# Graph kernel, last stage: the edge masks laid out with the chunks innermost, compared in bf16, and loaded by TensorE with a step

## The chip, the cores and the metric

The kernel runs on one core of one Trainium2 chip. The metric is the device time of one launch in microseconds (us). Lower is better.

## The reference

The reference is two layers of a graph network on 6250 nodes of 256 features with 100,000 edges, sorted by their destination. Only the second layer's graph part and what stands beside it matter here. In it every edge carries the message of its source node, weighted by a softmax over the edges that arrive at the same node:

```python
# sketch of L1_gnn: 4 heads of 64 features, edges e = (src, dst)
score[e] = leaky_relu(a_src[src[e]] + a_dst[dst[e]], 0.2)   # per head
alpha    = softmax of score over all edges with the same dst
out[n]   = sum over edges with dst == n of alpha[e] * (xn @ W)[src[e]]  + bias
x = x + elu(out) + L1_mix(xn)                                # L1_mix: a convolution part, in closed form
x = x + L1_ffn(layernorm(x))                                 # shared MLP, 4 experts, top 2 of them by a gate
```

## The kernel before

The nodes lie in T = 49 tiles of P = 128. The work of the last stage (function `layer1_outputs`) is done a tile at a time. To each tile belong CAP = 2304 edges, in STEPS = 18 chunks of 128: an edge stands on a partition, a chunk is a column. `g.e_dst` holds for every edge the number of its destination within the tile (0 to 127, or something outside it), as fp32, one column for each chunk; `g.node` holds 0 to 127 along the free axis on every partition.

For each tile VectorE builds the masks of all 18 chunks in one instruction (`build`, line 1979): `e_spreadh[edge, chunk, node]` is 1 where the edge goes to the node, in bf16, two buffers. They are used four times:

- `expand` (line 1849, ScalarE) copies them to fp32, `e_spread`.
- `turn_spread` (lines 2186 to 2194, TensorE) transposes them in three groups of six, st0 to st2, into `e_st`; ScalarE copies these to `e_spreadt` (line 1858). The mask is the operand that TensorE loads as weights, the identity streams.
- `pick` (line 2204, TensorE) loads each chunk's mask as weights and streams 13 bf16 columns of `e_runh`: it fetches each node's maximal score.
- `sums` (line 2221, TensorE) loads each chunk's fp32 mask as weights and streams the 260 fp32 columns of the weighted messages. Each of its 18 products is two load and matmul pairs in the trace, so 36 of each in a tile.

`fetch` (line 2212) loads `e_spreadt`, not the masks themselves.

The order on each engine is written out by hand. `turns` runs over turns, and in each turn over a list of steps, each for the tile that is so many turns late:

```python
DVE_ORDER = ("build@0 exponents@1 finish@2 scan@0 norm@3 tangent@1 scale@1 last_of_run@0 gate_1@3 sum_up@2 gate_2@3 "
             "node_max@0 gate_3@3 weigh@3 attend@0 outputs@3")
PE_ORDER = ("scores@0 residual@1 turn_run@0 st0@0 turned@3 st1@0 layer_1@3 st2@0 pick@0 sums@1 layer_2@3 "
            "lift0@-1 fetch@0 turn_weighed@3 outputs@3 turn_mixed@0 lift1@-1")
```

The names that the prediction uses, by engine. VectorE (DVE): `scan` (line 1987) waits for ScalarE's copy of the turned scores, `norm` (2090) for GpSimd's roots, `last_of_run` (1991 to 1996) makes `e_runh`, `weigh` (2142) waits for TensorE's `layer_2`, `attend` (2095 to 2104) ends with `e_mixed`. ScalarE (ACT): `copies0` and `copies1` (1891, 1892) evict what `lift0` and `lift1` made, `square2` (1897) squares it for the norm, then `expand` and `rows` (1853). TensorE (PE): `lift0` and `lift1` (2229, 2231) are the convolution part, `turned` (2257), `layer_1` (2265 to 2273) and `layer_2` (2279, 2281) the MLPs. GpSimd (POOL): `roots` (1828 to 1834) takes the norms to the power -1/2, and the gathers of messages (1819) stand before and behind it.

Of the kernel before, what the change touches and what calls it, by code (L numbers as in the profile page):

```python
# [19 lines left out]
BF16 = mybir.dt.bfloat16  # L20
ALU = mybir.AluOpType
# [3 lines left out]
P = 128  # L25
N = 6250
D = 256
T = (N + P - 1) // P
# [3 lines left out]
STEPS = 18  # L32
# [1642 lines left out]
def layer1_outputs(nc, g):  # L1675


    with ExitStack() as ctx:
        sb = lambda n, s, d=F32: ctx.enter_context(nc.sbuf_tensor(n, s, d))
# [3 lines left out]

        messages = sb("e_messages", [P, 3, STEPS, TBL])
        own = sb("e_own", [P, 4, TBL])
        spread, spread_h, spread_t = sb("e_spread", [P, STEPS, P]), sb("e_spreadh", [P, 2, STEPS, P], BF16), sb("e_spreadt", [P, STEPS, P], BF16)
        ident_h = sb("e_identh", [P, P], BF16)
        score, first = sb("e_score", [P, 2, STEPS, 4]), sb("e_first4", [P, STEPS, 4])
        rows_t, run = sb("e_rowst", [S4, 2 * P]), sb("e_run", [S4, P])
        run_last, rest = sb("e_runlast", [P, STEPS, 4]), sb("e_rest", [P, STEPS, 4])  # L1690
        run_h = sb("e_runh", [P, STEPS, 13], BF16)
# [37 lines left out]
        st_ps = bank("e_st", BF16)  # L1729
        row_ps, fetch_ps, agg_ps, m_ps, f_ps = bank("e_rowps"), bank("e_fetchps"), bank("e_aggps"), [bank("e_m0"), bank("e_m1")], [bank("e_f0"), bank("e_f1")]  # L1730
# [7 lines left out]
        s = {n: sem("e_" + n) for n in names}  # L1738
# [8 lines left out]
        def uses(t, n):  # L1747

            return 16 * (t // n + 1)
# [213 lines left out]
        def _(dve):  # L1963
# [6 lines left out]
            def wide(x, n):  # L1970
                return x.unsqueeze(2).broadcast_to([P, x.shape[1], n])

            def edges(x, t):
                return x[:, t * STEPS:(t + 1) * STEPS]

            def build(t):
                if t >= 2:
                    dve.wait_ge(s["expanded"], t - 1)
                dve.tensor_tensor(spread_h[:, t % 2, :, :], g.node[:, :].unsqueeze(1).broadcast_to([P, STEPS, P]), wide(edges(g.e_dst, t), P), ALU.is_equal).then_inc(s["spread_ready"], 1)
                dve.tensor_copy(first[:, :, :], wide(edges(g.e_first, t), 4))  # L1980
                dve.wait_ge(messages_in[t % 3], STEPS * uses(t, 3))
                dve.tensor_copy(score[:, t % 2, :, :], messages[:, t % 3, :, D:D + 4]).then_inc(s["scores_ready"], 1)
# [163 lines left out]
            def outputs(t):  # L2146
                dve.wait_ge(s["expert_done"], t + 1)
                if t >= 2:
                    dve.wait_ge(result_out[t % 2], 16 * (t // 2))
                dve.tensor_tensor(result[:, t % 2, :], rows(t), f_ps[1][:, 0:D], ALU.add).then_inc(s["result_ready"], 1)  # L2150

            dve.memset(gate[:, :], -1.0)
            dve.memset(weight[:, 4:5], 1.0)
            dve.memset(root_in[:, :, :], 1.0)
            dve.memset(tiny[:, :], 1e-15)
# [17 lines left out]
            dve.drain()  # L2173
            dve.sem_inc(s["bn_ready"], 1)
            turns({"build": build, "scan": scan, "last_of_run": last_of_run, "node_max": node_max, "exponents": exponents, "scale": scale, "finish": finish,
                   "tangent": tangent, "sum_up": sum_up, "norm": norm, "attend": attend, "gate_1": gate_1, "gate_2": gate_2, "gate_3": gate_3,
                   "weigh": weigh, "outputs": outputs}, DVE_ORDER)

        @block.tensor
        def _(pe):  # L2180
# [6 lines left out]
            def turn_spread(r):  # L2187
                def part(t):
                    pe.wait_ge(s["spread_ready"], t + 1)
                    pe.wait_ge(s["st_copied"], t * 3 + r)  # L2190
                    for j in range(6):
                        last = pe.transpose(st_ps[:, j * P:(j + 1) * P], spread_h[:, t % 2, r * 6 + j, :], ident_h[:, :])  # L2192
                    last.then_inc(s["st_done"], 1)
                return part

# [4 lines left out]
            def pick(t):  # L2200
                pe.wait_ge(s["spread_ready"], t + 1)
                pe.wait_ge(s["runh_ready"], t + 1)
                for j in range(STEPS):
                    last = pe.matmul(row_ps[:, j * 13:(j + 1) * 13], spread_h[:, t % 2, j, :], run_h[:, j, :], start=True, stop=True)  # L2204
                last.then_inc(s["picked_done"], 1)

            def fetch(t):
# [7 lines left out]
            def sums(t):  # L2215
                pe.wait_ge(s["agg_ready"], t)
                pe.wait_ge(s["expanded"], t + 1)
                for half in range(2):
                    pe.wait_ge(s["scaled"], t * 2 + half + 1)
                    for j in range(half * HALF, half * HALF + HALF):  # L2220
                        last = pe.matmul(agg_ps[:, 0:D + 4], spread[:, j, :], messages[:, t % 3, j, 0:D + 4], start=j == 0, stop=j == STEPS - 1)  # L2221
                last.then_inc(s["agg_done"], 1)

            def lift(r):
# [68 lines left out]
            def outputs(t):  # L2293
# [4 lines left out]
                for c in range(2):  # L2298
                    last = pe.matmul(f_ps[1][:, 0:D], hid_x2t[:, c, :], x_w3[:, c, :], start=False, stop=c == 1)
                last.then_inc(s["expert_done"], 1)  # L2300
            pe.wait_ge(s["weights"], LOADS)
            turns({"scores": scores, "st0": turn_spread(0), "st1": turn_spread(1), "st2": turn_spread(2), "turn_run": turn_run, "pick": pick, "fetch": fetch,
                   "sums": sums, "lift0": lift(0), "lift1": lift(1), "turn_mixed": turn_mixed, "residual": residual, "turned": turned, "layer_1": layer_1, "layer_2": layer_2,
                   "turn_weighed": turn_weighed, "outputs": outputs}, PE_ORDER)

# [11 lines left out]
def build(nc, g):  # L2317
    with ExitStack() as ctx:
# [42 lines left out]
        g.clear_semaphores(nc)  # L2361
        layer1_edges_of_any_order(nc, g)
        layer1_outputs(nc, g)


# [41 lines left out]
```

## Time and profile before

| | |
|---|---|
| time, median of 3 runs | 4195.46 us (4192.41 to 4197.46) |
| the profiled execution | 4195.51 us, span 4193.8 us |
| mean granted TensorE clock | 0.866 of full speed, 0.81 from 2540 to 4100 us |
| last stage | from about 2364 us to the end |
| one turn of it | 35.34 us in most turns, up to 36.4 |
| busy in the span | TensorE 77%, its weight loads 66%, VectorE 61%, ScalarE 41%, GpSimd 53% |

The profile is of one execution. Busy shares are means over stages with different limits; for this change only the last stage counts, and in it the order of one turn. In rows of the trace PE is a matmul and PEld is the weight load that goes with it; an entry "x18" is eighteen instructions merged, from the start of the first to the end of the last.

### The profile page before, as it was taken

Reading aid. Unit: us, or ns where it says so; the run is one execution under the profiler, and the core shown is the slowest. Engines: PE = TensorE matmul, PEld = TensorE weight load, DVE = VectorE, ACT = ScalarE, POOL = GpSimd, SP = SyncE. Lnnn points to the kernel's source line nnn. Section 1 sums busy time; section 2 is a strip of 40 time slices with the busy share of each in tenths; the row PEclk is TensorE's granted clock in tenths of the full one; section 3 lists DMA queues with packets and bytes.
Section 4 is the critical chain, followed back from the end, with each engine's and each line's share of the span. In section 5 each row is a group of like instructions: output and inputs, shape, how many; then the busy total and the mean of one; then the engine's idle time right before and its main releaser. Section 6 shows DMA issues by size and latency. Waiting matters only on the chain. (4 is left out here: it accounts for less than half of the span.)

```text
span 4193.8 us, 60524 instructions
## 1 busy us (share of the span) xinstructions
PE 3220.7 (77%) x18623; PEld 2774.6 (66%) x18623; DVE 2568.7 (61%) x7144; ACT 1727.7 (41%) x4514; POOL 2238.8 (53%) x2269
## 2 busy tenths in 40 slices
PE   0269979889888778999468457777778877778877
PEld 0147668778777667888457446666666666666665
DVE  6445455656666561000576468877878888778775
ACT  0035534444444232333123245555555555555553
POOL 2167777777777402222440276666666666666660
PEclk9989989999999869999789768888887888888777
DMA  4153344444444316777344533333333333333330
GB/s 137 46 185 100 109 120 129 126 130 124 126 128 134 84 52 210 232 234 229 108 142 131 145 96 92 93 94 94 93 94 94 93 91 94 94 91 93 92 88 13
DMA packets 320777, 488.39 MB, mean 116 GB/s; under 512 B 55600, under 2 KB 242187, under 8 KB 320459
## 3 DMA queue, kind: packets, MB, share of 16 engines
q0 software_dynamic: 94752, 264.28, 22.7%
q1 hardware_dynamic: 225707, 220.27, 16.5%
q8 instruction: 151, 2.47, 0.3%
q14 instruction: 167, 1.37, 0.1%
HBM read 398.73 MB, written 85.63 MB: 115 GB/s over the span
## 5 line engine op out<-in xcount | busy, mean ns | idle before, releaser
L1819 POOL DMA_INDIRECT e_messages<-att_table,e_src x882 | 986.9, 1119 | 293.0 <-issue 293.0
L761 POOL DMA_INDIRECT b_messages<-sup_table,e_src x882 | 891.2, 1010 | 275.0 <-issue 267.7
L962 PE MATMUL b_agg<-b_messages,b_spread 128*128 128x256 f32 x1764 | 433.1, 396 | 84.0 <-DMA b_messages<-sup_table,e_src 84.0
L962 PEld LDWEIGHTS b_agg<-b_messages,b_spread 128*128 128x128 f32 x1764 | 336.3, 198 | 136.0 <-issue 90.2
L2221 PE MATMUL e_aggps<-e_messages,e_spread 128*128 128x260 f32 x1764 | 402.7, 387 | 0.0
L2221 PEld LDWEIGHTS e_aggps<-e_messages,e_spread 128*128 128x128 f32 x1764 | 334.1, 192 | 49.8
L1330 POOL DMA_INDIRECT d_rows<-xe_table,slot_token x112 | 105.8, 945 | 410.3 <-PE d_turn L1370 260.4
L772 ACT ACTIVATE b_spread<-b_mask,e_weight 128x128 f32<-128x128 bf16 x882 | 267.4, 391 | 126.2 <-PE b_agg L962 124.4
L1359 DVE TENSOR_TENSOR d_y<-d_down,d_w 128x512 f32<-128x512 f32 x56 | 38.8, 692 | 388.1 <-PE d_down L1391 388.1
L2047 DVE TENSOR_TENSOR e_messages<-e_messages,e_ex 128x2304 f32<-128x2304 f32 x98 | 251.5, 2566 | 0.0
L1391 PE MATMUL d_down<-d_w,d_hidden 128*128 128x256 f32 x896 | 202.5, 379 | 0.0
L1041 PEld LDWEIGHTS b_q<-b_h1t,b_w 128*128 128x128 f32 x1568 | 195.8, 203 | 3.9
L806 ACT ACTIVATE b_hidden<-b_q,b_b 128x128 f32<-128x128 f32 x392 | 112.1, 368 | 206.4 <-PE b_q L1041 206.4
L1041 PE MATMUL b_q<-b_h1t,b_w 128*128 128x128 f32 x1568 | 194.4, 285 | 0.0
L1828 POOL TENSOR_SCALAR e_bounded<-e_rootin 128x4 f32<-128x4 f32 x52 | 13.8, 264 | 330.4 <-ACT e_squares L1897 278.4
L1023 PE MATMUL b_down<-b_w,b_hidden 128*128 128x256 f32 x784 | 182.3, 386 | 1.6 <-ACT b_hidden L806 1.6
L1391 PEld LDWEIGHTS d_down<-d_w,d_hidden 128*128 128x128 f32 x896 | 166.0, 190 | 20.3
L2242 PE MATMUL e_f<-ident,e_mixed 128*128 128x128 f32 x196 | 50.0, 404 | 156.6 <-DVE e_mixed L2104 156.6
L2095 DVE RECIPROCAL e_divisor<-e_divisor 128x512 f32<-128x512 f32 x49 | 164.0, 3347 | 0.4
L1023 PEld LDWEIGHTS b_down<-b_w,b_hidden 128*128 128x128 f32 x784 | 144.9, 190 | 25.3 <-ACT b_hidden L806 2.2
L2273 PE MATMUL e_f<-e_xft,e_xw 128*128 128x128 f32 x784 | 156.9, 385 | 0.0
L2273 PEld LDWEIGHTS e_f<-e_xft,e_xw 128*128 128x128 f32 x784 | 155.7, 303 | 0.0
(442 smaller groups left out, 7499.0 us busy)
## 6 DMA issues: line engine op xcount, KB each, us to landing
d_w<-L_ffn_down SPq DMA_DIRECT2D x56, 640.0 KB, 5.3
d_w<-L_ffn_up SPq DMA_DIRECT2D x56, 514.0 KB, 4.2
conv<-c_conv SPq DMA_DIRECT2D x49, 384.0 KB, 2.8
e_conv<-conv SPq DMA_DIRECT2D x49, 384.0 KB, 3.6
y_table<-d_y SPq DMA_DIRECT2D x56, 256.0 KB, 2.2
b_messages<-sup_table,e_src POOLq DMA_INDIRECT x882, 2.8
e_messages<-att_table,e_src POOLq DMA_INDIRECT x882
att_table<-c_table SPq DMA_DIRECT2D x49, 134.0 KB, 2.0
```

Source lines behind the costliest of these rows:

```text
L761: pool.indirect_dma_start(messages[:, q % MSG, j, :], None, g.sup_table[:, :], bass.IndirectOffsetOnAxis(ap=g.e_src[:, e:e + 1], axis=0)). ...
L772: last = act.activation(spread[:, q % SPR, j, :], mask[:, q % MSK, j, :], ACT.Copy, scale=g.e_weight[:, e:e + 1])
L806: last = act.activation(hidden[:, o, :], up_ps[u][:, c * P:(c + 1) * P], ACT.Relu, bias=b_1[:, o:o + 1])
L962: last = pe.matmul(agg_ps[t % 2][:, 0:D], spread[:, q % SPR, c % HALF, :], messages[:, q % MSG, c % HALF, :], start=j == 0, stop=j == STEP ...
L1023: pe.matmul(down_ps[:, 0:D], hidden[:, o, :], w_2[:, o, :], start=o == 0, stop=False)
L1041: last = pe.matmul(up_ps[u][:, (o % 4) * P:(o % 4 + 1) * P], w_1[:, c, o * P:(o + 1) * P], h1_t[:, c, :], start=c == 0, stop=c == 1)
L1391: last = pe.matmul(down_ps[i % 2][:, r * D:(r + 1) * D], hidden[:, i % 2, c, r * P:(r + 1) * P], w_2[:, i % WB, c * D:(c + 1) * D], start= ...
L1819: pool.indirect_dma_start(messages[:, t % 3, j, :], None, g.att_table[:, :], bass.IndirectOffsetOnAxis(ap=g.e_src[:, t * STEPS + j:t * STE ...
L2047: dve.tensor_tensor(features, features, e.rearrange("p (j h) -> p j h", h=4).unsqueeze(3).broadcast_to([P, HALF, 4, 64]), ALU.mult)
L2095: dve.reciprocal(divisor[:, :, :], divisor[:, :, :])
L2221: last = pe.matmul(agg_ps[:, 0:D + 4], spread[:, j, :], messages[:, t % 3, j, 0:D + 4], start=j == 0, stop=j == STEPS - 1)
L2273: last = pe.matmul(f_ps[0][:, e * P:(e + 1) * P], x_w1[:, e, c, :], xf_t[:, c, :], start=c == 0, stop=c == 1)
```

## The change

The masks are stored as `[edge, node, chunk]` in place of `[edge, chunk, node]`, in bf16 and in fp32. The comparison takes both inputs in bf16: a table `e_nodesteps` with every node number repeated for the 18 chunks, and `e_dsth`, a bf16 copy of `g.e_dst`; both are made once, ahead of the first turn, by two new VectorE instructions. In the comparison all three patterns run over 18 adjacent chunks innermost. One chunk's mask is then no longer 128 adjacent elements: TensorE loads it with a step of 18 elements, 36 bytes in bf16 and 72 bytes in fp32. The transposed masks `e_spreadt` keep their layout. The order of the steps on all engines is the same as before.

```diff
-        spread, spread_h, spread_t = sb("e_spread", [P, STEPS, P]), sb("e_spreadh", [P, 2, STEPS, P], BF16), sb("e_spreadt", [P, STEPS, P], BF16)
+        spread, spread_h, spread_t = sb("e_spread", [P, P, STEPS]), sb("e_spreadh", [P, 2, P, STEPS], BF16), sb("e_spreadt", [P, STEPS, P], BF16)
+        node_steps, dst_h = sb("e_nodesteps", [P, P, STEPS], BF16), sb("e_dsth", [P, T * STEPS], BF16)
...
-                dve.tensor_tensor(spread_h[:, t % 2, :, :], g.node[:, :].unsqueeze(1).broadcast_to([P, STEPS, P]), wide(edges(g.e_dst, t), P), ALU.is_equal).then_inc(s["spread_ready"], 1)
+                dve.tensor_tensor(spread_h[:, t % 2, :, :], node_steps[:, :, :], edges(dst_h, t).unsqueeze(1).broadcast_to([P, P, STEPS]), ALU.is_equal).then_inc(s["spread_ready"], 1)
...
             dve.memset(gate[:, :], -1.0)
+            dve.tensor_copy(node_steps[:, :, :], g.node[:, :].unsqueeze(2).broadcast_to([P, P, STEPS]))
+            dve.tensor_copy(dst_h[:, :], g.e_dst[:, :])
...
-                        last = pe.transpose(st_ps[:, j * P:(j + 1) * P], spread_h[:, t % 2, r * 6 + j, :], ident_h[:, :])
+                        last = pe.transpose(st_ps[:, j * P:(j + 1) * P], spread_h[:, t % 2, :, r * 6 + j], ident_h[:, :])
...
-                    last = pe.matmul(row_ps[:, j * 13:(j + 1) * 13], spread_h[:, t % 2, j, :], run_h[:, j, :], start=True, stop=True)
+                    last = pe.matmul(row_ps[:, j * 13:(j + 1) * 13], spread_h[:, t % 2, :, j], run_h[:, j, :], start=True, stop=True)
...
-                        last = pe.matmul(agg_ps[:, 0:D + 4], spread[:, j, :], messages[:, t % 3, j, 0:D + 4], start=j == 0, stop=j == STEPS - 1)
+                        last = pe.matmul(agg_ps[:, 0:D + 4], spread[:, :, j], messages[:, t % 3, j, 0:D + 4], start=j == 0, stop=j == STEPS - 1)
```

## Rows read from the trace of the kernel before

**Rows 1.** Waits of VectorE, 2500 to 4050 us: line, releaser, total us, times, longest
```profile
DVE e_run L1987 <- ACT e_rowst L1853: 72.3, 44, 2.0
DVE e_xf L2090 <- POOLq L1834: 50.2, 44, 4.8
DVE e_hidx L2142 <- PE e_f L2281: 21.4, 37, 1.2
```

**Rows 2.** Timeline, end of a turn: start us, length us, instruction [idle before <-releaser]
```profile
2991.89 0.69 DVE L2104 TENSOR_TENSOR e_mixed<-e_mixed,e_divisor 128x512 f32<-128x512 f32 x1
...
2992.63 1.12 PE L2242 MATMUL e_f<-ident,e_mixed 128*128 128x128 f32 x4 [3.24 <-DVE e_mixed L2104]
2992.82 2.55 DVE L1979 TENSOR_TENSOR e_spreadh<-node,e_dst 128x2304 bf16<-128x2304 f32 x1
...
2993.60 0.48 ACT L1892 COPY e_cat<-e_m 128x384 f32<-128x384 f32 x1
...
2994.89 1.49 PE L2231 MATMUL e_m<-e_wpw,e_conv 128*128 128x128 f32 x6
...
2997.42 1.49 ACT L1897 ACTIVATE e_squares<-e_cat 128x1536 bf16<-128x1536 f32 x1
...
2998.90 2.10 ACT L1849 CAST e_spread<-e_spreadh 128x2304 f32<-128x2304 bf16 x1
2999.09 0.24 POOL L1828 TENSOR_SCALAR e_bounded<-e_rootin 128x4 f32<-128x4 f32 x1 [5.69 <-ACT e_squares L1897]
...
3001.29 0.42 DVE L1987 TENSOR_TENSOR_SCAN e_run<-e_rowst 72x128 f32<-72x128 f32 x1 [1.70 <-ACT e_rowst L1853]
...
3002.75 0.41 DVE L2090 TENSOR_SCALAR e_xf<-e_xrows,e_mv,e_root 128x256 f32<-128x256 f32 x1 [1.03 <-POOLq L1834]
```

**Rows 3.** Timeline, middle of a turn
```profile
2975.11 0.27 DVE L1672 CAST e_runh<-e_rest 128x72 bf16<-128x72 f32 x1
...
2975.53 0.53 PEld L2204 LDWEIGHTS e_rowps<-e_runh,e_spreadh 128*128 128x128 bf16 x18
2975.56 0.60 PE L2204 MATMUL e_rowps<-e_runh,e_spreadh 128*128 128x13 bf16 x18
...
2985.47 0.42 DVE L2142 TENSOR_TENSOR e_hidx<-e_f,e_xb 128x256 f32<-128x256 f32 x1 [0.40 <-PE e_f L2281]
...
3001.89 0.50 PE L2192 MATMUL e_st<-e_identh,e_spreadh 128*128 128x128 bf16 x6
...
3011.36 8.14 PE L2221 MATMUL e_aggps<-e_messages,e_spread 128*128 128x260 f32 x36
...
3019.67 0.97 PEld L2281 LDWEIGHTS e_f<-e_xw,e_hidx 128*128 128x128 f32 x8
```

**Rows 4.** Groups of instructions, whole span: count | busy us, mean ns
```profile
L1979 DVE TENSOR_TENSOR e_spreadh<-node,e_dst 128x2304 bf16<-128x2304 f32 x49 | 125.1, 2552 | 0.1
L833 DVE TENSOR_TENSOR b_mask<-node,e_dst 128x1152 bf16<-128x1152 f32 x98 | 130.2, 1352 | 4.2 <-ACT b_spread L772 4.1
```

**Rows 5.** Groups of VectorE, 1530 to 1540 us
```profile
L1218 DVE TENSOR_TENSOR r_part<-r_places,r_oh 128x392 f32<-128x392 f32 x2 | 1.1, 564 | 0.1
...
L1212 DVE TENSOR_TENSOR r_places<-r_rank,r_running 128x392 f32<-128x392 f32 x1 | 0.8, 812 | 0.1
```

**Rows 6.** Line 2204 alone: duration ns min/median/max
```profile
L2204 PEld LDWEIGHTS e_rowps<-e_runh,e_spreadh x882: 95/96/151, 2409.9 to 4113.2; 128*128 128x128 bf16 x177
L2204 PE MATMUL e_rowps<-e_runh,e_spreadh x882: 168/168/220, 2410.0 to 4113.2; 128*128 128x13 bf16 x177
```

**Rows 7.** Stretches: us, busy (count) of PE, PEld, DVE, ACT, POOL, granted clock, DMA share, GB/s
```profile
2975.00:2985.00 10.00, 10.00 (x72) 8.89 (x72) 7.39 (x40) 5.26 (x17) 7.57 (x9) 0.98 0.41 111
...
2993.00:2997.00 4.00, 3.52 (x16) 3.03 (x15) 3.70 (x8) 2.10 (x7) 0.40 (x1) 0.50 0.26 81
```

**Rows 8.** Timeline, start of the last stage, and a `lift` group at the high clock
```profile
2386.99 0.17 DVE L2158 TENSOR_TENSOR e_bnt<-bn_mv 128x6 f32<-128x6 f32 x1 [20.97 <-DMA e_wpw<-L_mix_w_pw]
...
2985.61 0.83 PE L2231 MATMUL e_m<-e_wpw,e_conv 128*128 128x128 f32 x6
```

## The prediction

> **What bounds the kernel now.** I read the waits of VectorE over the steady part of the last stage first, because VectorE is the engine that the change relieves. In that window it waits in three places only, and in nearly every turn [rows 1]: before `scan` for ScalarE (72.3 us in 44 turns, 1.64 each), before `norm` for GpSimd's roots (50.2 us, 1.14 each), before `weigh` for TensorE (21.4 us, in 37 of the 44). Then I read the timeline of one turn backwards from the first two, to see what they hang on [rows 2]. `attend` ends on VectorE at 2992.58. From there the work goes over other engines: ScalarE squares the result and copies out `lift0` (ends 2994.08), TensorE does `lift1` (matmuls end at 2996.38), ScalarE copies that, squares it (2997.42, 1.49 us) and expands the masks (2998.90, 2.10 us); GpSimd starts the roots when the square is there (2999.09); `scan` starts at 3001.29 and `norm` at 3002.75. The build of the masks runs from 2992.82 to 2995.37, beside this chain and not in it. The expansion reads the masks 3.5 us after they are ready, since it stands behind the square in ScalarE's order.
>
> The other half of a turn goes from `norm` to `weigh` [rows 3]. VectorE finishes `e_runh` at 2975.38, TensorE starts `pick` at 2975.53, and `sums` and `layer_2` follow without a gap, until `weigh` at 2985.47, for which VectorE has waited 0.40 us. So in this half TensorE's chain `pick`, `sums`, `layer_2` ends last in 37 turns of 44, by 0.58 us on average [rows 1], and what is added to it is added to the turn.
>
> **The change, part by part.**
>
> *The comparison on VectorE.* It takes 2552 ns for 2304 elements, 49 times [rows 4]. No row has a two-input VectorE instruction with all operands in bf16 that is large, so I bound it: not faster at all, 2552 ns; or two elements in the time of one, which is what 1152 elements cost, 1352 ns [rows 4]. I take 1352, as all three operands are 16 bit wide and run over adjacent elements. It saves 1.20 us a turn, 49 x 1.20 = 59 us of VectorE's busy time. On the path it is worth nothing: `scan` would be ready 1.2 us earlier and would wait 1.70 + 1.20 = 2.90 us in place of 1.70, as nothing in the chain over ScalarE, TensorE and GpSimd starts earlier [rows 2]. The cover is that chain; only if it were over 2.7 us shorter (1.70 + 1.03) would VectorE's own work set the turn, and then the build would count in full. The steps behind the build that also come earlier (`exponents`, `finish`) feed ScalarE steps that stand behind `expand`.
>
> The page "VectorE: DVE Perf Modes" of the Trainium skill (The perf-mode tier table) says that a `tensor_tensor` runs at two elements per cycle when all of its operands are bf16 in SBUF; it gives 1224 ns for 2048 elements. No row of this trace shows that mode, and since the build is off the path the sum is the same with or without the rule.
>
> *The two new instructions.* One writes 2304 elements, one 882. At one element per ns, as the build, that is under 2.6 + 1.1 us, once. VectorE waits 20.97 us for weights to land right behind them [rows 8], so they cost nothing; without that cover they would cost 3.7 us once.
>
> *The expansion on ScalarE.* It reads and writes the same 2304 elements, still adjacent in both. 2.10 us as before.
>
> *Loads with a step, the price of a step.* No row shows TensorE loading weights with a step. The nearest is VectorE [rows 5]: line 1212 reads one of its inputs in SBUF with a step of 49 fp32 elements and takes 812 ns for 392 elements, where line 1218 takes 564 ns for as many adjacent ones. So a stepped read costs (812 - 564) / 392 = 0.63 ns more than an adjacent one, 1.04 + 0.63 = 1.67 ns an element. As an estimate I take that 1.67 ns is the time in which SBUF gives a partition's next element when it lies far from the last, whoever asks.
>
> *`sums`, fp32.* 36 matmuls take 8.14 us; with the last one's 0.38 us taken off, and the first longer, they start every 219 to 222 ns [rows 3]. A load by itself needs less: the eight loads of line 2281, which have only 64 columns to hide behind, take 0.97 us, so (0.97 - 0.19) / 7 = 111 ns each [rows 3]. With a step a load of 128 columns would need 128 x 1.67 = 214 ns. That still fits under 219, by 5 ns. At the low clock matmuls are slower and hide it too. Cost 0. Bounds: below 0, because loads that are hidden now can't gain; above, twice 111 = 222 ns is 3 ns over, 36 x 3 = 0.1 us a turn; three times, 333 ns, is 114 ns over, 4.1 us a turn.
>
> *`pick`, bf16.* 18 matmuls in 0.60 us, the last one 0.17 [rows 3, 6]: (0.60 - 0.17) / 17 = 25 ns from one to the next, with only 13 columns to hide a load behind. A load of 128 bf16 columns is thus over four times as fast as one of fp32. If it reads 32 columns in each of four streams at once, a step makes it 32 x 1.67 = 53 ns. That adds 18 x (53 - 25) = 0.50 us a turn. Bounds: 0, if the load has room under 25 ns; if a stepped load falls back to the fp32 rate, 18 x (111 - 25) = 1.5 us; if all four streams share one supply, 128 x 1.67 = 214 ns, 18 x 189 = 3.4 us. I take 0.50, the case that the stepped row gives without further assumptions on sharing.
>
> *The transposes, bf16.* Six matmuls in 0.50 us, one 0.22: 56 ns apart, with 128 columns each [rows 3]. 53 ns fits under it, cost 0; at 111 ns 18 x 55 = 1.0 us a turn; at 214 ns 18 x 158 = 2.8 us, of which the wait for `xf` hides part of the first group.
>
> A rule speaks against the change here. "SBUF — State Buffer" of the Trainium skill (Door 1: The DMA port swizzle) says that SBUF is read in lines of 16 bytes and that each access to a new line pays a penalty unless the line is hit twice; masks with steps of 36 and 72 bytes hit each line once. The row of line 1212 agrees (0.63 ns per element), on VectorE. "TensorE: Matmul & The Clock Gate" (Weight-path perf modes) says that the fast weight load of non-fp32 weights stays on for any column step up to 1,024 elements; 18 is within. No row shows either for stepped weights.
>
> *The sum.* The profiled execution took 4195.5 us, as the median of the runs (4195.46). Comparison 0, new instructions 0, expansion 0, `sums` 0, transposes 0, `pick` 0.50 us in each of 49 tiles. It stands on the path in 37 of 44 turns, in the others the first part of it is hidden; I count nine tenths, 49 x 0.50 x 0.9 = 22 us. 4195.5 + 22 = 4218 us.
>
> **The rivals.**
>
> *Nothing moves* (27%). The load of bf16 masks has room under 25 ns, or a step costs TensorE less than VectorE; the comparison is off the path, whether it gets faster or not (if it doesn't, the time is the same). For it: a load of line 2204 lasts 96 ns (151 at most) and its matmul 168 [rows 6], while they follow each other every 25 ns, so several are under way at once and what paces `pick` may be the issue of instructions, not the load. Against it: line 1212. Time 4195.5 us.
>
> *TensorE pays more* (18%). The fast load is lost for stepped masks: 1.5 us in `pick`, 1.0 us in the transposes, less 0.3 us for the first of their three groups, which lies in the wait for `norm`: 2.2 us a turn, 49 x 2.2 = 108, 4303 us. Or the fp32 load goes over its cover: at 333 ns 49 x 4.1 = 200 us, 4396 us. It decides from 219 ns on, each 10 ns over being 36 x 49 x 0.01 = 18 us. For it: there are only 5 ns between my estimate and the cover. Against it: the low end of the estimates.
>
> *Faster, by the clock* (15%). TensorE's granted clock was 0.98 from 2975 to 2985 us and 0.50 from 2993 to 2997 [rows 7], which is 1.2 GHz of the two levels 1.2 and 2.4; ahead of the fall TensorE had idled 3.24 us, until `e_mixed` came [rows 2]. In the low stretch lies `lift1`, on the path: 1.49 us for six matmuls in place of the 0.83 of the same line at the high clock [rows 2, 8], and its three transposes. If loads that last longer keep the clock up in such stretches, a turn gains about 0.6 us: 49 x 0.6 = 29 us, 4166 us. It decides when more than half of the groups of line 2231 that now take 1.49 us take 0.83. Against it: that idle time ends with VectorE's `attend`, which the change does not bring nearer to TensorE's previous work.
>
> **How the numbers follow.** The forecast has 40%, nothing moves 27%, TensorE pays more 18%, faster 15%. A measurement of this kernel tells about 0.2%, 8.4 us, from no change; 22 us are 0.5%. The likeliest case by itself spans 4204 to 4235 (a third to nearly twice the 0.50 us). The low end of the whole range, 4180, takes in no change and half of the clock's gain; the high end, 4305, the lost fast load; the fp32 case above it and a full gain from the clock stay out, together under 2 in 10. Slower holds the forecast and the dearer case, 58%.
>
> **What would show it.** Right: the comparison at about 1350 ns; the wait of VectorE before `scan` at 2.8 to 2.9 us a turn in place of 1.7; the 18 matmuls of line 2204 over 1.0 to 1.1 us in place of 0.60; those of line 2221 still over 8.0 to 8.1 us; the wait before line 2142 about 0.5 us longer than 0.58. Wrong: `pick` at 0.60 us (no cost), or line 2221 with more than 225 ns from one matmul to the next (then TensorE sets the turn), or a wait before `scan` that does not grow although the comparison is shorter, which would mean that the chain over ScalarE hung on the build after all and the time falls by up to 59 us.

## The result, and the profile after

| | before | after |
|---|---|---|
| median (lowest to highest) of 4 runs, us | 4193.93 (4192.10 to 4197.46) | 4237.36 (4235.16 to 4238.28) |
| profiled execution: time, span | 4195.51, 4193.8 | 4236.71, 4234.9 |
| VectorE busy, us | 2568.7 | 2510.6 |
| TensorE matmul, weight load busy, us | 3220.7, 2774.6 | 3270.7, 2877.0 |
| mean turn of the last stage, from `scan` to `scan`, 2540 to 4050 us | 35.53 | 36.56 |

The ratio is 1.0102 [1.0087, 1.0118]: the change makes the kernel 43 us slower. That is the forecast's side and inside its whole range of 4180 to 4305 us, but twice its 22 us, and 2 us above the 4204 to 4235 that the likeliest case was to span.

VectorE's waits over the steady part of the last stage answer to [rows 1]; the columns are total us, times, longest.

```profile
DVE e_run L1988 <- ACT e_rowst L1854: 119.9, 42, 3.2
DVE e_hidx L2143 <- PE e_f L2284: 64.9, 42, 2.2
DVE e_xf L2091 <- POOLq L1835: 47.5, 43, 3.9
```

The same three waits are left. The one before `scan` grew from 1.64 to 119.9 / 42 = 2.85 us, as much as the comparison became shorter. The one before `norm` stayed (1.14, now 1.10). The one before `weigh`, for TensorE, grew from 0.49 (21.4 us over all 44 turns) to 64.9 / 43 = 1.51: 1.02 us more, which is the whole growth of the turn (36.56 - 35.53 = 1.03).

One turn of the timeline, which answers to [rows 2, 3]: start and length in us, instruction, idle time before it and its releaser.

```profile
3002.44 0.69 DVE L2105 TENSOR_TENSOR e_mixed<-e_mixed,e_divisor 128x512 f32<-128x512 f32 x1
...
3003.38 1.35 DVE L1980 TENSOR_TENSOR e_spreadh<-e_nodesteps,e_dsth 128x2304 bf16<-128x2304 bf16 x1
...
3005.45 1.49 PE L2234 MATMUL e_m<-e_wpw,e_conv 128*128 128x128 f32 x6
...
3009.45 2.09 ACT L1850 CAST e_spread<-e_spreadh 128x2304 f32<-128x2304 bf16 x1
...
3011.84 0.42 DVE L1988 TENSOR_TENSOR_SCAN e_run<-e_rowst 72x128 f32<-72x128 f32 x1 [2.89 <-ACT e_rowst L1854]
...
3021.46 1.26 PE L2207 MATMUL e_rowps<-e_runh,e_spreadh 128*128 128x13 bf16 x18 [0.58 <-DVEq L1997]
...
3022.58 8.55 PE L2224 MATMUL e_aggps<-e_messages,e_spread 128*128 128x260 f32 x36
...
3032.45 0.42 DVE L2143 TENSOR_TENSOR e_hidx<-e_f,e_xb 128x256 f32<-128x256 f32 x1 [1.63 <-PE e_f L2284]
```

From the end of `attend` (3002.44 + 0.69 = 3003.13) to `scan` (3011.84) it is 8.71 us, to the hundredth what it was (2992.58 to 3001.29), though the masks are ready 1.2 us sooner. In the other half, `pick` takes 1.26 us in place of 0.60 and `sums` 8.55 in place of 8.14: 1.07 us more.

Single instructions, which answer to [rows 4, 6]: shortest, median and longest in ns.

```profile
L1980 DVE TENSOR_TENSOR e_spreadh<-e_nodesteps,e_dsth x49: 1349/1352/1359, 2390.7 to 4135.5; 128x2304 bf16<-128x2304 bf16 x49
L2207 PEld LDWEIGHTS e_rowps<-e_runh,e_spreadh x882: 139/165/173, 2407.6 to 4154.2; 128*128 128x128 bf16 x177
L2224 PEld LDWEIGHTS e_aggps<-e_messages,e_spread x1764: 301/316/337, 2444.7 to 4188.4; 128*128 128x128 f32 x196
```

The comparison takes 1352 ns, the expansion is unchanged, a bf16 load lasts 165 ns (96 before) and an fp32 load 316 (190 before). From the timeline the matmuls of `pick` now start every (1.26 - 0.21) / 17 = 62 ns, where it was 25; those of `sums` every 228 ns in the steady part (233 with the longer first one), where it was 219 to 222.

Granted clock, the stretches that answer to [rows 7]:

```profile
3021.40:3031.40 10.00, 9.94 (x58) 9.94 (x59) 7.35 (x38) 4.42 (x15) 7.55 (x8) 1.00 0.41 111
3003.55:3007.55 4.00, 3.52 (x16) 3.03 (x15) 3.48 (x13) 2.10 (x7) 0.00 (x0) 0.50 0.09 33
```

It still falls to 0.50 where `lift1` runs on the path, which still takes 1.49 us there; its other group of a turn takes 0.83 us, as before. From 2540 to 4050 us the mean granted clock is 0.82, before it was 0.81. Nothing of the size of the rival "faster, by the clock" came of it.

### The profile page after: what moved, and what is told of

The parts are those of the page before. It is cut to its first block and busy times, and to the rows that moved or that the text cites. A ratio compares the mean times of both kernels' runs of the same rounds, so it can differ in the third digit from the quotient of the medians.

```text
span 4234.9 us, 60526 instructions
## 1 busy us (share of the span) xinstructions
PE 3270.7 (77%) x18623; PEld 2877.0 (68%) x18623; DVE 2510.6 (59%) x7146; ACT 1726.9 (41%) x4514; POOL 2217.5 (52%) x2269
## 5 line engine op out<-in xcount | busy, mean ns | idle before, releaser
L1820 POOL DMA_INDIRECT e_messages<-att_table,e_src x882 | 964.6, 1094 | 292.8 <-issue 292.8
L2224 PE MATMUL e_aggps<-e_messages,e_spread 128*128 128x260 f32 x1764 | 422.3, 399 | 0.0
L2224 PEld LDWEIGHTS e_aggps<-e_messages,e_spread 128*128 128x128 f32 x1764 | 409.0, 316 | 1.6
L1655 PEld LDWEIGHTS c_conv<-c_pairt,c_wconv 128*128 128x128 f32 x1176 | 151.2, 205 | 4.7
```

What stands on the lines that cost most here:

```text
L1655: last = pe.matmul(out, w_conv[:, c, o * P:(o + 1) * P], pair_t[:, b, 2 + c, :], start=c == 0, stop=c == 1)
L1820: pool.indirect_dma_start(messages[:, t % 3, j, :], None, g.att_table[:, :], bass.IndirectOffsetOnAxis(ap=g.e_src[:, t * STEPS + j:t * STE ...
L2224: last = pe.matmul(agg_ps[:, 0:D + 4], spread[:, :, j], messages[:, t % 3, j, 0:D + 4], start=j == 0, stop=j == STEPS - 1)
```

## The experiments

Two theories stood against each other after the result. The first: TensorE's stepped loads cost everything, in `pick` and in `sums`, and the shorter comparison gives nothing. The second: the comparison does give something, and the loads take that and 43 us more. Then come the price of a step, the order of the steps, and another layout. All ratios are to the kernel before on the same chip, whose medians were 4192 to 4194 us.

**The loads without their step** (e1 to e4). Each kernel is the changed one, where one user of the masks, or all three, loads 128 adjacent elements of the same tile. It thus takes wrong columns. Where `pick` does so (all three, and `pick` alone), two instructions of `node_max` get another operand, so that no infinity arises: a factor of 1 in place of 1e30, and a minimum in place of a maximum. Their sizes stay the same. Shown for `pick`; the others have the same edit.

```diff
-last = pe.matmul(row_ps[...], spread_h[:, t % 2, :, j], run_h[:, j, :], ...)
+last = pe.matmul(row_ps[...], spread_h[:, t % 2, :, :].rearrange("p n j -> p (n j)")[:, j * P:(j + 1) * P], run_h[:, j, :], ...)
```

> The changed kernel, but all three users of the masks on TensorE (transposes, pick, sums) load 128 adjacent elements in place of every 18th. The elements are then not one chunk's mask, and two constants of the node maximum are changed so that no infinity arises; the instructions and their sizes are the same. It keeps the fast comparison (1.35 us in place of 2.55) and takes every step out of TensorE's loads. Theory (the comparison is covered by the chain over ScalarE, TensorE and GpSimd): the time is that of the kernel before, 4194 us, ratio 1.000 within 0.002, with the wait before scan at 2.9 us a turn. Rival (the shorter comparison does count, and the loads cost more than they seem): up to 49 x 1.20 = 59 us faster, 4135 us, ratio 0.986.

> The changed kernel, only the loads of sums (fp32) made adjacent; the elements loaded are then not one chunk's mask. Theory (9 ns more for each of 36 loads are on the path): 36 x 9 = 0.33 us a turn back at least, with the first load's share 0.41, 16 to 20 us of the 43: 4218 to 4221 us, ratio 1.006. Rival (sums lies beside other work, only pick counts): the time of the changed kernel, 4237 us, ratio 1.010.

> The changed kernel, only the loads of pick (bf16) made adjacent; the elements loaded are then not one chunk's mask, and two constants of the node maximum are changed so that no infinity arises. Theory (18 loads of 62 ns in place of 25 are on the path): 0.66 us a turn back, less what is hidden anyway, 24 to 32 us: 4205 to 4213 us, ratio 1.004. Rival (the whole cost sits in sums and in what its slower loads do to the clock): 4230 us or more.

> The changed kernel, only the loads of the three groups of transposes (bf16) made adjacent; the elements loaded are then not one chunk's mask. Theory (63 ns in place of 56 at the high clock, nothing at the low one, partly in waits): 18 x 7 = 0.13 us a turn at most, 0 to 6 us: 4231 to 4237 us, ratio 1.009 to 1.010. Rival (the transposes delay layer_1 and so the whole half turn): more than 10 us back, under 4227 us.

| loads adjacent in | median, us | ratio | below the changed kernel |
|---|---|---|---|
| all three | 4188.94 | 0.9992 [0.9983, 1.0001] | 1.10% |
| `sums` | 4217.66 | 1.0061 [1.0047, 1.0075] | 0.41% |
| `pick` | 4206.95 | 1.0035 [1.0021, 1.0049] | 0.67% |
| transposes | 4234.85 | 1.0106 [1.0090, 1.0121] | -0.04% |

VectorE's waits when all three load adjacent elements:

```profile
DVE e_run L1988 <- ACT e_rowst L1854: 122.5, 43, 3.2
DVE e_xf L2091 <- POOLq L1835: 48.7, 44, 3.9
DVE e_hidx L2143 <- PE e_f L2284: 24.2, 38, 1.5
```

The comparison is as fast as in the changed kernel (1352 ns), no load has a step, and the time is that of the kernel before, to 0.1%. So the shorter comparison is worth nothing here, within the interval of 0.1%: it is all in the wait before `scan`. The second theory falls. Each ratio set against the 1.0102 of the changed kernel gives the last column. The parts of the cost add up: 0.41 + 0.67 - 0.04 = 1.04%, where all three together give 1.10% and the change cost 1.02%. All four times came out as their first theories said. `pick` has about 28 us of it, `sums` about 17, the transposes nothing that can be measured. With `sums` alone, and with `pick` alone, adjacent, VectorE's wait for TensorE is (one line of each kernel):

```profile
DVE e_hidx L2143 <- PE e_f L2284: 51.3, 43, 1.8
```

```profile
DVE e_hidx L2143 <- PE e_f L2284: 37.7, 43, 1.5
```

From 64.9 us that is 13.6 and 27.2 less, in 43 turns 0.32 and 0.63 us each, the same split.

**The price of a step** (e5). The step of the loads in `pick` and `sums` goes round with the tile, over 1, 2, 3, 4, 6, 8, 12 and 18 elements, so its total time says nothing; its result is not the reference's. It is one execution, with six or seven tiles for each step. `node_max` has the same two operands as in e1. From step 2 on all loads of a tile start at the tile's first element.

```diff
+flat = spread_h[:, t % 2, :, :].rearrange("p n j -> p (n j)")
+if t % 8 == 1: last = pe.matmul(outp, flat[:, slice(0, 128 * 2, 2)], run_j, ...)
+# the same for steps 3, 4, 6, 8, 12, 18, and for sums with spread
```

> The changed kernel, with the step of the loads changed from tile to tile: in pick (bf16) and sums (fp32) the step is 1, 2, 3, 4, 6, 8, 12 or 18 elements by the tile's number modulo 8. What is loaded is then not one chunk's mask, and two constants of the node maximum are changed so that no infinity arises. One look, for the distance between two loads at each step. Theory (a read that leaves the neighbourhood of the last one costs TensorE a fixed time, whatever the distance): bf16 stays near 25 ns at small steps, and from some step on stands at 62 ns up to 18; fp32 at 219 and 228 in the same way. Rival (the cost grows with the distance): 62 ns at step 18 and clearly less, 40 to 50, at 8 and 12. A second rival: the loss is that bf16 elements are no longer adjacent in pairs: 62 ns already at step 2.

Timeline, one group of `pick` each at steps 1, 3, 4, 6, 8 and 18:

```profile
2981.29 0.60 PE L2209 MATMUL e_rowps<-e_runh,e_spreadh 128*128 128x13 bf16 x18 [0.51 <-DVEq L1997]
...
2762.00 0.62 PE L2213 MATMUL e_rowps<-e_runh,e_spreadh 128*128 128x13 bf16 x18
...
2797.42 0.73 PE L2215 MATMUL e_rowps<-e_runh,e_spreadh 128*128 128x13 bf16 x18 [0.61 <-DVEq L1997]
...
2543.29 0.98 PE L2217 MATMUL e_rowps<-e_runh,e_spreadh 128*128 128x13 bf16 x18
...
2870.18 1.25 PE L2219 MATMUL e_rowps<-e_runh,e_spreadh 128*128 128x13 bf16 x18
...
3234.63 1.26 PE L2223 MATMUL e_rowps<-e_runh,e_spreadh 128*128 128x13 bf16 x18 [0.68 <-DVEq L1997]
```

The fp32 loads of `sums` by themselves, at steps 1, 2, 3, 6, 12 and 18, over the stage: busy us, mean ns, idle us before them.

```profile
L2242 PEld LDWEIGHTS e_aggps<-e_messages,e_spread 128*128 128x128 f32 x252 | 48.7, 196 | 7.5
L2244 PEld LDWEIGHTS e_aggps<-e_messages,e_spread 128*128 128x128 f32 x216 | 43.9, 206 | 5.6
L2246 PEld LDWEIGHTS e_aggps<-e_messages,e_spread 128*128 128x128 f32 x216 | 47.2, 252 | 0.0
L2250 PEld LDWEIGHTS e_aggps<-e_messages,e_spread 128*128 128x128 f32 x216 | 48.8, 307 | 0.0
L2254 PEld LDWEIGHTS e_aggps<-e_messages,e_spread 128*128 128x128 f32 x216 | 58.1, 369 | 0.0
L2256 PEld LDWEIGHTS e_aggps<-e_messages,e_spread 128*128 128x128 f32 x216 | 49.7, 315 | 0.0
```

Worked out for all eight steps, from the timeline's groups at the high clock (the last matmul taken off, and in fp32 what the longer first one has more) and from the loads' mean:

| step, elements | 1 | 2 | 3 | 4 | 6 | 8 | 12 | 18 |
|---|---|---|---|---|---|---|---|---|
| bf16: ns from one matmul to the next | 25 | 25 | 27 | 33 | 47 | 61 | 60 | 62 |
| fp32: ns from one matmul to the next | 219 | 219 | 219 | 233 | 224 | 240 | 267 | 228 |
| fp32: mean ns of a load | 196 | 206 | 252 | 326 | 307 | 337 | 369 | 315 |

In bf16 the price grows up to a step of 8 elements, 16 bytes, and is flat from there: neither the same at any step, nor ever more with distance, nor 62 ns already at step 2, so none of the three expectations held. In fp32 it doesn't even rise steadily: 48 bytes (step 12) is the dearest, and of the steps from 16 bytes on the 72 bytes of this change are among the cheap ones. A step of two elements costs no time between matmuls in either; the fp32 load itself lasts 206 ns there in place of 196, which its matmul of 219 ns hides. At step 18 the pace is that of the changed kernel, 62 and 228 ns, where each chunk starts one element further on.

**The step moved to ScalarE** (e6). The fp32 masks keep the old layout, and the expansion reads the stepped side.

```diff
-act.copy(spread[:, :, :], spread_h[:, t % 2, :, :])
+act.copy(spread[:, :, :], spread_h[:, t % 2, :, :].rearrange("p n j -> p j n"))
-last = pe.matmul(agg_ps[:, 0:D + 4], spread[:, :, j], messages[...], ...)
+last = pe.matmul(agg_ps[:, 0:D + 4], spread[:, j, :], messages[...], ...)
```

> The changed kernel, but the fp32 masks keep the old layout with each chunk's 128 nodes adjacent; ScalarE's expansion reads the bf16 masks with a step of 18 elements. All results are computed as in the reference. It takes the step out of the loads of sums and puts one into ScalarE's 2304-element copy. Theory (the copy before is 2.10 us and rows behind it has about 1.0 us of slack against GpSimd's roots): if ScalarE pays 0.6 ns an element, as VectorE's row did, the copy takes 3.5 us, of which 0.4 us a turn shows, so 16 to 20 us gained and as much lost: 4230 to 4240 us, ratio 1.010. Rival (ScalarE reads with a step at no cost): as with adjacent sums, 4218 us, ratio 1.006.

```profile
L1850 ACT CAST e_spread<-e_spreadh x49: 4252/4253/4335, 2423.8 to 4214.9; 128x2304 f32<-128x2304 bf16 x49
```

```profile
DVE e_run L1988 <- ACT e_rowst L1854: 206.1, 41, 5.3
```

4284.87 us, 1.0223 [1.0209, 1.0237]. The first fence is the expansion's duration, the second VectorE's wait before `scan`. A stepped read costs ScalarE (4253 - 2095) / 2304 = 0.94 ns an element more than an adjacent one, half as much again as the 0.63 of VectorE's row (which was fp32, with a step of 196 bytes); the expansion took 2.16 us more and the wait before `scan` grew by as much, to 5.03. The wait before `norm` (1.10) is gone, which hides half of it; what is left, about 1 us a turn, is the 47 us by which it is above the changed kernel. Both expectations were too low: the first had sized the step from VectorE's row, the rival had it free. `sums`' loads are back at 190 ns and its group at 8.14 us, but the 0.41 us a turn of that hardly came through: VectorE's wait for TensorE is 61.2 us in place of 64.9. In its place stands a wait that the changed kernel doesn't have, of TensorE ahead of its transposes for ScalarE's copy of earlier ones, 22.7 us over the same stretch.

**The order of the steps** (e7, e8). If the comparison is worth nothing because the expansion stands behind `square4` ahead of `rows`, then it should be worth something where the expansion is taken out of that chain. Both kernels have this edit, e7 on the kernel before and e8 on the changed one.

```diff
-ACT_ORDER = ("expand@1 rows@0 exps@1 st0@0 ...
+ACT_ORDER = ("rows@0 exps@1 expand@1 st0@0 ...
-DVE_ORDER = ("build@0 exponents@1 finish@2 scan@0 norm@3 tangent@1 scale@1 last_of_run@0 ...
+DVE_ORDER = ("build@0 exponents@1 finish@2 scan@0 last_of_run@0 norm@3 tangent@1 scale@1 ...
-PE_ORDER = ("scores@0 residual@1 turn_run@0 st0@0 turned@3 st1@0 layer_1@3 st2@0 pick@0 sums@1 ...
+PE_ORDER = ("scores@0 residual@1 turn_run@0 st0@0 pick@0 turned@3 st1@0 layer_1@3 st2@0 sums@1 ...
```

> The kernel before with its masks and comparison, but three steps moved in the hand-written orders: ScalarE does rows and exps ahead of expand, VectorE last_of_run right behind scan, TensorE pick ahead of turned. It fills VectorE's waits before scan and norm with work that the second half of the turn has to do. Theory (two waits of 1.64 and 1.14 us a turn are cover, not work, and pick's 0.6 us leaves the half turn that TensorE sets): 0.5 to 0.9 us a turn, 25 to 45 us faster than before, ratio 0.990 to 0.994. Rival (the half turn behind norm is set by layer_1 and sums alone, and expand, now later, delays ScalarE's copies of the transposes and of xf): no gain or slower, ratio 1.000 to 1.005.

> The changed kernel with the same three moves in the orders. Here scan can start 1.2 us earlier than with the slow comparison, as rows no longer stands behind expand, and pick's dearer loads lie in a wait of TensorE. Theory: pick's 0.66 us is hidden, sums' 0.41 us is not; 0.4 to 0.5 us a turn slower than the reordered kernel before, ratio to the kernel before 0.995 to 1.003. Rival (with rows early the comparison is on the path, so that its 1.2 us count): faster than the reordered kernel before, ratio under 0.990.

VectorE's waits, first of e7, then of e8:

```profile
DVE e_gates L2116 <- ACT e_gatee L1937: 43.2, 44, 1.7
DVE e_xf L2090 <- POOLq L1834: 39.9, 46, 1.7
DVE e_hidx L2142 <- PE e_f L2281: 21.3, 41, 0.7
```

```profile
DVE e_hidx L2143 <- PE e_f L2284: 44.4, 45, 1.2
DVE e_xf L2091 <- POOLq L1835: 40.9, 45, 1.2
DVE e_run L1988 <- ACT e_rowst L1854: 37.6, 45, 1.2
DVE e_gates L2117 <- ACT e_gatee L1938: 23.5, 29, 1.7
```

e7: 4134.66 us, 0.9855 [0.9840, 0.9870]; e8: 4125.68 us, 0.9838 [0.9824, 0.9851]. The order alone is worth 60 us, more than the 25 to 45 expected; which of its moves brings how much, no run separates. And in it the change is 9 us *faster*, where the theory had it slower by 0.4 to 0.5 us a turn and only the rival had it faster. The two intervals overlap, but each run of e8 is below each of e7 on the same chip. In e7 no wait before `scan` is left, so VectorE's own work, the build too, lies on the path; with the short comparison there is a wait of 0.84 us there again. The sign of the change hangs on the order of the steps around it.

`sums` still takes 8.53 us for 36 in e8 and 8.11 in e7. That this doesn't show has a cause that the expectation left out. `pick` now stands just ahead of `turned`, and with its stepped loads it lasts until `xf` is there: TensorE waits for `xf` 0.3 us in all of the steady part, where it is 24.5 us in e7. The granted clock from 4.0 to 7.5 us behind `scan` is 0.61 on average, against 0.50 in e7, and `layer_1` gets done sooner.

**Pairs** (e9, e10). The table says that a step of two is free. So the masks lie as 9 pairs of chunks, each with 128 nodes and the pair's two chunks innermost; e9 in the old order, e10 in that of e7 and e8. The transposes and `sums` have the same edit as `pick`, which is the one shown.

```diff
-dve.tensor_tensor(spread_h[:, t % 2, :, :], node_steps[:, :, :], edges(dst_h, t).unsqueeze(1).broadcast_to([P, P, STEPS]), ALU.is_equal)
+dve.tensor_tensor(spread_h[:, t % 2, :, :, :], node_steps[:, :, :].unsqueeze(1).broadcast_to([P, HALF, P, 2]),
+                  edges(dst_h, t).rearrange("p (g k) -> p g k", k=2).unsqueeze(2).broadcast_to([P, HALF, P, 2]), ALU.is_equal)
-last = pe.matmul(row_ps[...], spread_h[:, t % 2, :, j], run_h[:, j, :], ...)
+last = pe.matmul(row_ps[...], spread_h[:, t % 2, j // 2, :, j % 2], run_h[:, j, :], ...)
```

> The changed kernel with another layout of the masks: nine pairs of chunks outermost, then the 128 nodes, then the two chunks of a pair, so that a chunk's mask is loaded with a step of 2 elements (4 bytes in bf16, 8 in fp32); the comparison is still in bf16 with adjacent elements innermost, but only two of them. All results are computed as in the reference. Theory (at step 2 the runs with changing steps had 25 ns in bf16 and 219 in fp32, as for adjacent elements; the comparison is off the path in this order): comparison 1.35 us, line of pick 0.60 us for 18, sums 219 ns, time of the kernel before, ratio 1.000 within 0.002. Rival (rows of two elements break VectorE's fast rate: comparison back at 2.55 us): the same time, but the comparison's row shows it.

> The pairs layout with rows and exps ahead of expand, last_of_run behind scan and pick ahead of turned. All results are computed as in the reference. Theory (the reordered changed kernel, 4126 us, still pays 9 ns in each of 36 fp32 loads of sums, 0.33 to 0.41 us a turn, while pick's dearer loads lie in a wait): 16 to 20 us less than it, 4106 to 4110 us, ratio to the kernel before 0.979 to 0.980. Rival (there the half turn hangs on VectorE or on GpSimd's roots and not on sums): 4120 to 4126 us, ratio 0.983.

Durations in e9 in ns:

```profile
L2208 PEld LDWEIGHTS e_rowps<-e_runh,e_spreadh x882: 96/97/152, 2407.6 to 4108.0; 128*128 128x128 bf16 x177
...
L1980 DVE TENSOR_TENSOR e_spreadh<-e_nodesteps,e_dsth x49: 1350/1352/1358, 2390.8 to 4089.4; 128x2304 bf16<-128x2304 bf16 x49
```

The comparison is as fast as with 18 innermost, and the loads are as short as before the change. e9 takes 4189.37 us, 0.9992 [0.9983, 1.0001], as e1 and as expected: in the old order the short comparison is neutral, and so are loads with a step of two. e10 takes 4122.63 us, 0.9829 [0.9815, 0.9842]. That is 0.26% below e7, from which it differs in the comparison and in a step of two, and their intervals barely overlap, so it is the second kernel in which the short comparison gains in this order. From e8 its interval can't tell it: the theory's 4106 to 4110 us missed, the rival's 4120 to 4126 held in its number, and the 9 ns a matmul that `sums` saves against e8 didn't come through. VectorE's waits in e10:

```profile
DVE e_gates L2118 <- ACT e_gatee L1938: 42.9, 45, 1.2
...
DVE e_run L1989 <- ACT e_rowst L1854: 37.5, 45, 1.2
DVE e_hidx L2144 <- PE e_f L2285: 17.3, 40, 0.8
```

The wait for TensorE is 27 us shorter than in e8 and the wait for the gates of ScalarE 19 us longer, and the mean turn is 34.13 us in both. What the shorter loads save is lost on TensorE itself. Its waits for `xf`, of e8 and then of e10 (total us, times, longest), and a stretch of 3.5 us of one turn from `turned` on, again of e8 and then of e10, with the granted clock as the third number from the end:

```profile
PE e_f L2260 <- DVE e_xf L2091: 0.3, 1, 0.3
```

```profile
PE e_f L2261 <- DVE e_xf L2092: 26.3, 45, 0.9
```

```profile
3012.30:3015.80 3.50, 3.41 (x24) 3.27 (x24) 3.50 (x4) 2.96 (x5) 2.94 (x2) 0.75 0.15 39
```

```profile
3010.18:3013.68 3.50, 3.50 (x19) 3.35 (x20) 3.50 (x4) 2.50 (x4) 2.93 (x2) 0.50 0.15 39
```

With the short loads TensorE stands idle again ahead of `turned`, and the granted clock from 4.0 to 7.5 us behind `scan` is 0.51 on average in place of 0.61. On average over these turns `layer_1` then ends 10.68 us behind `scan` in place of 10.25, and `sums`, which takes 8.12 us in place of 8.53, ends at 18.97 as against 18.99. That the longer `pick` is what keeps the clock up is read from these rows; no run changed the idle time alone.

## Why the prediction was half the size

- **The bound and the comparison** held. 1352 ns, a wait of 2.85 us before `scan` (2.8 to 2.9 foretold), 8.71 us of chain as before; e1 shows that nothing else came of it. Whether the layout or the bf16 inputs make it fast isn't shown, as no run compares in bf16 with the old layout. "VectorE: DVE Perf Modes" of the Trainium skill (The perf-mode tier table) would give 1224 x 2304 / 2048 = 1377 ns for it, an estimate; the trace agrees within 2%.
- **The new instructions and the expansion** cost nothing, as e1 equals the kernel before.
- **`sums`, "Cost 0", is the step that failed.** I had a load at 214 ns under a cover of 219, and took the 5 ns for a margin. The loads set a pace of 228 ns, 128 x 1.78, so they are over the cover by 9 ns: 36 x 9 = 0.32 us a turn, 0.41 us with the first one. The 7% by which the price per element was off turned a zero into 17 us. The rival "TensorE pays more" had exactly this threshold and this rate (18 us for 10 ns), but no time was worked out there for a small overrun.
- **`pick`, 0.50 us**, was the right mechanism and a quarter too cheap: 62 ns apart, by that reckoning 1.94 ns for each of 32 columns and not 1.67; 18 x 37 ns = 0.67 us, and the group measures 0.66 more. A bf16 load costs 62 / 228 = 0.27 of an fp32 one, which fits four streams at once, but no run shows the streams themselves.
- **The transposes**, "cost 0", are over their cover as well, at the high clock, where a group takes 0.53 us (rows below) in place of 0.50, 63 ns apart against 56. At the low clock both take 0.85 us. That is at most 0.1 us a turn in three groups, and e4 can't tell it from nothing.

Timeline of the changed kernel, two of a turn's groups of transposes:

```profile
3012.49 0.85 PE L2195 MATMUL e_st<-e_identh,e_spreadh 128*128 128x128 bf16 x6
...
3020.36 0.53 PE L2195 MATMUL e_st<-e_identh,e_spreadh 128*128 128x128 bf16 x6
```

- **The step's price, 1.67 ns "whoever asks"**, is not one figure for every reader and every step. e5 and e6 give 1.94 ns (bf16 load), 1.78 (fp32 load), and 4253 / 2304 = 1.85 for ScalarE, all above it; and in e5 the price changes with the step. The row of line 1212, from which it came, was no clean source either: its other input lies in PSUM, where TensorE writes its results, while both inputs of line 1218 lie in SBUF, so its 0.63 ns is not the step's alone. "SBUF — State Buffer" of the Trainium skill (Door 1: The DMA port swizzle), with lines of 16 bytes that want two hits, fits the bf16 loads roughly: free at 4 bytes, flat from 16; but 8 bytes already cost 33 - 25 = 8 ns, and in fp32 48 bytes cost more than 72. There the measurement decides.
- **The fast load** stays on with a step, as "TensorE: Matmul & The Clock Gate" of the Trainium skill (Weight-path perf modes) says. The trace agrees: 62 ns are far below the 228 ns of an fp32 load with the same step in elements.
- **On the path nine tenths** was near. In the steady part 1.03 of the 1.07 us came through, over all 49 tiles 43 us of 49 x 1.07 = 52, which is 0.83.
- **The clock** gave nothing in this order; `lift1` stayed at 1.49 us and 0.50. Where `pick` stands ahead of `turned` (e8), longer loads did raise the granted clock, in `layer_1` and not in `lift1`.

In sum, 0.66 + 0.41 in place of 0.50 + 0 a turn; with the nine tenths that would have been 47 us, and 43 were measured. The side and the kind of cost were foreseen, but the size missed by a term that was put at nothing. Left open is why an fp32 load with a step of 48 bytes is dearer than one with 72.

## What to carry to other kernels

- A cost hidden under a cover of 219 ns by an estimate of 214 isn't zero: where the margin is smaller than the estimate's error, give the overrun its own term and its own chance.
- Before giving an engine a faster layout, ask who else reads the tile. Here two chunks innermost bought VectorE the same 1352 ns as eighteen, and cost TensorE nothing.
- What a shorter instruction is worth depends on the order of the steps around it: the same edit cost 43 us in one order and gained 9 in another, and the order alone gained 60. Look at the order first.
- Shorter loads that open a gap on TensorE can lose behind it what they saved: here 0.41 us in `sums` went to a slower `layer_1`. Compare the granted clock behind the gap, as in e8 and e10.

## What the runs showed of the hardware

- A bf16 weight load of 128 columns, with a matmul of 13 columns behind it, starts every 25 ns with adjacent elements, 25 with a step of 4 bytes, 33 with 8, 47 with 12, and 60 to 62 from 16 to 36.
- An fp32 one with a matmul of 260 columns lasts 196 ns (adjacent), 252 at 12 bytes, 369 at 48 and 315 at 72, and starts every 219, 219, 267 and 228 ns.
- VectorE compares 2304 bf16 elements in 1352 ns with one input broadcast over the nodes, and in the same time with both broadcast and only two adjacent elements in a row (e9).
- ScalarE copies 2304 elements of a bf16 tile to fp32 in 4253 ns when it reads with a step of 36 bytes, in place of 2095.
- From 4.0 to 7.5 us behind `scan` the granted clock was 0.61 on average where TensorE had gone from `pick` to `turned` without a wait (e8), and 0.51 where it had waited 0.58 us a turn between them (e10).
